# Reordered waits, conversions and loads in a fused attention, convolution and mixture FFN kernel; the first two weight chunks issued from two engines

**Profile.** How to read it: one execution, slowest core, us unless ns; L and a number is a source line. 1 busy time by engine, 2 the same in 40 slices (tenths; PEclk the granted TensorE clock), 3 DMA queues, 4 the chain that set the end, 5 groups by cost and what they waited for, 6 DMA issues and landing times.

```text
span 138.6 us, 1666 instructions
## 1 busy us (share of the span) xinstructions
PE 129.3 (93%) x624; PEld 106.8 (77%) x624; DVE 89.8 (65%) x144; ACT 52.2 (38%) x88; POOL 0.6 (0%) x6
## 2 busy tenths in 40 slices
PE   7999989999999199999994999999999999999992
PEld 7777869888987077887883788778888788898891
DVE  3749999974885989999303999999910207701231
ACT  4399048559735693550069750060000104200000
POOL 1000000000000000000000000000000000000000
PEclk9999999999999959999999599999999999999999
DMA  3999999966399007032998000000241000000233
GB/s 134 344 365 374 411 414 377 415 253 140 99 263 252 7 0 151 0 76 58 348 235 189 2 0 0 0 0 0 77 166 64 0 0 0 0 0 5 76 118 109
DMA packets 14423, 19.14 MB, mean 138 GB/s; under 512 B 9136, under 2 KB 9808, under 8 KB 13520
## 3 DMA queue, kind: packets, MB, share of 16 engines
q1 hardware_dynamic: 14416, 19.04, 43.0%
HBM read 14.84 MB, written 4.19 MB: 137 GB/s over the span
## 4 chain that ended last, share of the span: by engine, by line
PE 48%; DVE 22%; DMA 13%; ACT 8%; issue 5%; SPq 1%; DVEq 0%; ACTq 0%
PE bank L708 11%; PE bank L709 11%; PE bank L710 11%; DMA w_raw<-in_lora_up 4%; DMA spilled<-x 3%; DMA x_sb<-spilled 3%; PE bank L704 3%; PE bank L766 3%; DVE mask_sb L522 3%; PE bank L767 3%; PE bank L772 3%; DVE x L489 2%; DMA w_raw<-in_attn_w2t 2%; DVE s L461 2%; DVE s_lo L479 2%
## 5 line engine op out<-in xcount | busy, mean ns | idle before, releaser
L708 PE MATMUL bank<-z_hi_sb,ffn_hi 128*128 128x512 f32 (+1 forms) x36 | 14.1, 391 | 0.0
L709 PE MATMUL bank<-z_hi_sb,ffn_lo 128*128 128x512 f32 (+1 forms) x36 | 13.8, 384 | 0.0
L710 PE MATMUL bank<-z_lo_sb,ffn_hi 128*128 128x512 f32 (+1 forms) x36 | 13.7, 381 | 0.0
L565 DVE TENSOR_TENSOR x<-bank,x 128x512 f32<-128x512 f32 x7 | 4.7, 689 | 13.6 <-PE bank L710 13.6
L709 PE MATMUL bank<-s_hi,cond_lo_sb 128*128 128x512 f32 (+1 forms) x36 | 13.2, 366 | 0.0
L710 PE MATMUL bank<-s_lo,cond_hi_sb 128*128 128x512 f32 (+1 forms) x36 | 13.2, 366 | 0.0
L708 PE MATMUL bank<-s_hi,cond_hi_sb 128*128 128x512 f32 (+1 forms) x36 | 13.2, 366 | 0.0
L766 PE MATMUL bank<-z_hi_sb,down_hi 128*128 128x512 f32 x32 | 12.7, 397 | 0.0
L767 PE MATMUL bank<-z_hi_sb,down_lo 128*128 128x512 f32 x32 | 12.5, 390 | 0.0
L364 ACT CAST z_hi_sb<-mask_sb 128x512 fp32r<-128x512 f32 x8 | 5.0, 620 | 13.2 <-DVE mask_sb L522 13.2
L724 PEld LDWEIGHTS bank<-mix,x_sb 128*128 128x128 f32 x64 | 8.4, 191 | 0.4
(11 more groups left out here) (129 smaller groups left out, 258.5 us busy)
## 6 DMA issues: line engine op xcount, KB each, us to landing
x_sb<-in_x SPq DMA_DIRECT2D x8, 256.0 KB, 7.1
x<-in_x_t SPq DMA_DIRECT2D x2, 1024.0 KB, 9.3
spilled<-x SPq DMA_DIRECT2D x8, 256.0 KB, 2.8
x_sb<-spilled SPq DMA_DIRECT2D x8, 256.0 KB, 6.2
out<-x SPq DMA_DIRECT2D x7, 256.0 KB, 2.0
w_raw<-in_attn_w SPq DMA_DIRECT2D x4, 256.0 KB, 3.7
w_raw<-in_attn_w2t SPq DMA_DIRECT2D x4, 256.0 KB, 4.0
mask_sb<-in_mask SPq DMA_DIRECT2D x2, 512.0 KB, 6.3
```

What stands on the lines that cost most here:

```text
L565: nc.vector.tensor_tensor(x1[:, g, c, :], out_ps[c][:, :], x1[:, g, c, :], ALU.add).then_inc(out_ok, 1)
L708: pe.matmul(dst, lhs_hi, rhs_hi, start=first, stop=False)
L709: pe.matmul(dst, lhs_lo, rhs_hi, start=False, stop=False)
L710: return pe.matmul(dst, lhs_hi, rhs_lo, start=False, stop=last)
```

**Old kernel.**

| | before |
|---|---|
| time, median of 3 (us) | 141.39 (140.72 to 141.44) |
| profiled execution: time, span (us) | 140.42, 138.6 |
| mean granted TensorE clock | 0.975 |
| TensorE matmul busy | 129.3 us, 93% |
| VectorE busy | 89.8 us, 65% |
| ScalarE busy | 52.2 us, 38% |
| HBM read, written | 14.84 MB, 4.19 MB |

**Task.**

```python
def reference(x, cond_128, fside_S_0, ...):          # x: (32, 32, 512) float32
    # cond: a small gelu MLP on cond_128 gives softmax weights att over 8 kernels
    agg_w = einsum('bk,koi->boi', att, weight); agg_b = att @ bias_k
    c = einsum('boi,bih->boh', agg_w, x) + agg_b[:, :, None]
    # masked attention: 512 x 512
    attn = einsum('ds,td->st', w1, w2) * sparse_mask
    x = x + gelu(einsum('bds,st->bdt', c, attn) + b2)
    # grouped convolution, 9 taps, 4 groups, plus a context term and a bias
    z = conv1d(x, taps, padding=4, groups=4) + (cond_128 @ c_weight.T)[:, :, None] + fside_S_0[None, :, None]
    # FFN: base product and 8 low-rank experts mixed by a router
    base = einsum('bsi,oi->bso', z, W_org)
    coeffs = softmax(mean(z, 1) @ Wq.T @ lora_keys.T / sqrt(128))
    h = einsum('bsi,eir->bser', z, lora_down)
    return x + base + einsum('be,bser,ero->bso', coeffs, h, lora_up)
```

**Modification.**

- SyncE issues w2's chunk 0 first, and ScalarE issues w1's chunk 0 ahead of its own work.
- The Wq tile moves from the mask's buffer to the last quarter of s32, and its load behind that of the FFN weights. The zeros at the edges are written right after the masking.
- `regroup(0, 1)` and `regroup(0, 2)` are issued as their spills are done, and not after the last spill; the load of lora_up stands ahead of the last two spills of group 1.
- On ScalarE the one-hot copy moves ahead of the first gelu, half of the cast of lora_down ahead of `gelu(0, 2)`, and the Exp table is loaded ahead of the casts of lora_up.
- On VectorE the halves of lora_down, the edges, the bias and the halves of lora_up change places.
- On TensorE `cond` starts with its four bias matmuls; `y_pair` works two y chunks of group 1 together, terms with the low half of cond last; `conv` runs by terms over all four groups in place of group by group, low half of the input last; the router's scores come one chunk of h later.

```diff
@@ -129,7 +129,7 @@
         z32, edge32 = mask_sb, mask_sb
-        wq_sb = mask_sb[:, 0, :]
+        wq_sb = s32[:, 3, :]
         mix_prod = s32[:, 0:2, :].rearrange("p a (u o k) -> p (a u) o k", o=C, k=KC)
@@ -246,7 +246,7 @@
 
-            load_w(0)
+            sp.dma_start(w2_raw[:, 0, :], attn_w2t[0]).then_inc(w2_in[0], 16)
             sp.dma_start(small_sb[:, :], small).then_inc(small_in, 16)
@@ -264,11 +264,11 @@
             load_x(1)
-            sp.wait_ge(s_masked, Q)
-            sp.dma_start(wq_sb, wq).then_inc(wq_in, 16)
             sp.wait_ge(w2_hi_ok, Q - 1)
...
             sp.dma_start(ffn_raw[:, :, :], ffn_w).then_inc(ffn_in, 16)
+            sp.wait_ge(s_lo_ok, Q)
+            sp.dma_start(wq_sb, wq).then_inc(wq_in, 16)
             load_x1(1)
@@ -277,15 +277,18 @@
             spill(0, 2)
+            regroup(0, 1)
             spill(0, 3)
-            for n in range(1, Q):
-                regroup(0, n)
-
-            for n in range(Q):
-                spill(1, n)
+            regroup(0, 2)
+            regroup(0, 3)
+
+            spill(1, 0)
+            spill(1, 1)
             sp.wait_ge(down_hi_ok, Q)
...
             sp.dma_start(up_raw[:, :, :], lora_up).then_inc(up_in, 16)
+            spill(1, 2)
+            spill(1, 3)
             sp.wait_ge(main_hi_ok, Q)
@@ -375,6 +378,7 @@
 
+            act.dma_start(w1_raw[:, 0, :], attn_w1[0]).then_inc(w1_in[0], 16)
             act.wait_ge(ones_ok, 1)
@@ -405,34 +409,35 @@
 
+            act.wait_ge(const_in, 16)
+            nc.scalar.copy(flat(edge2)[2 * ER:P, :].rearrange("p (n b) -> p n b", b=BG),
+                           cpart("onehot", P, 2 * ER).unsqueeze(1).broadcast_to([P - 2 * ER, M * GROUPS, BG])).then_inc(onehot_ok, 1)
             act.wait_ge(ctx_step, 3)
...
             gelu(0, 1)
-            act.wait_ge(const_in, 16)
-            nc.scalar.copy(flat(edge2)[2 * ER:P, :].rearrange("p (n b) -> p n b", b=BG),
-                           cpart("onehot", P, 2 * ER).unsqueeze(1).broadcast_to([P - 2 * ER, M * GROUPS, BG])).then_inc(onehot_ok, 1)
+            act.wait_ge(down_in, 16)
+            hi_of_weight(down_raw, down_hi, down_hi_ok, (0, 1))
             gelu(0, 2)
...
             gelu(0, 3)
-            act.wait_ge(down_in, 16)
-            hi_of_weight(down_raw, down_hi, down_hi_ok, (0, 1))
-            act.wait_ge(ffn_in, 16)
             for q in range(Q):
...
             hi_of_main(0)
-            hi_of_weight(down_raw, down_hi, down_hi_ok, (2, 3))
             gelu(1, 0)
             gelu(1, 1)
+            hi_of_weight(down_raw, down_hi, down_hi_ok, (2, 3))
+            act.wait_ge(ffn_in, 16)
             hi_of_weight(ffn_raw, ffn_hi, ffn_hi_ok, (0, 1))
...
             gelu(1, 3)
+            load_table(ACT.Exp, 2)
             act.wait_ge(up_in, 16)
@@ -614,6 +619,8 @@
                 mask_chunk(q)
+            dve.wait_ge(s_masked, Q)
+            zero_edges()
             for q in range(Q):
@@ -624,37 +631,37 @@
             mix_group(1)
+            bias_group(1)
             residual(0, 0)
-            bias_group(1)
-            residual(0, 1)
             dve.wait_ge(conv_hi_ok, 2)
             nc.vector.tensor_tensor(conv_lo[:, :], conv_raw[:, 0, :], conv_hi[:, 0, :].bitcast(F32), ALU.subtract).then_inc(conv_lo_ok, 1)
-            residual(0, 2)
-            dve.wait_ge(keys_mm, 1)
-            zero_edges()
-            residual(0, 3)
+            residual(0, 1)
             for g in range(NG):
...
                                         conv_hi[0:2 * ER, 1, :].bitcast(F32), ALU.subtract).then_inc(conv_lo_ok, 1)
-            for q in range(Q):
-                lo_of_cond(1, q)
+            residual(0, 2)
             lo_of_weight(down_raw, down_hi, down_lo, down_hi_ok, down_ok, (0, 1))
+            residual(0, 3)
+            lo_of_cond(1, 0)
+            lo_of_cond(1, 1)
             second_edge(0)
+            lo_of_cond(1, 2)
+            lo_of_cond(1, 3)
             lo_of_edge(0)
...
             residual(1, 1)
-            lo_of_weight(down_raw, down_hi, down_lo, down_hi_ok, down_ok, (2, 3))
             transpose_z(0, 0)
...
             transpose_z(0, 3)
+            lo_of_weight(down_raw, down_hi, down_lo, down_hi_ok, down_ok, (2, 3))
             lo_of_z(0, 2)
             lo_of_z(0, 3)
+            sum_z(0)
             residual(1, 2)
-            sum_z(0)
             residual(1, 3)
@@ -662,14 +669,14 @@
             router(0)
+            dve.wait_ge(y_mm, 2 * Q)
+            lo_of_weight(up_raw, up_hi, up_lo, up_hi_ok, up_ok, range(Q))
             coef_to_rows(0)
...
             lo_of_main(1)
-            dve.wait_ge(y_mm, 2 * Q)
-            lo_of_weight(up_raw, up_hi, up_lo, up_hi_ok, up_ok, range(Q))
             for j in range(Q):
@@ -710,14 +717,15 @@
             def cond(g):
+
                 pe.wait_ge(bias_ok, g + 1)
+                for q in range(Q):
+                    if g:
+                        pe.wait_ge(cond_lo, q + 1)
+                    pe.matmul(cond_ps[q][:, :], ones_r[:, :], bias_rhs[:, g, :], start=True, stop=False)
                 pe.wait_ge(mix_ok, g + 1)
...
                 for q in range(Q):
-                    if g:
-                        pe.wait_ge(cond_lo, q + 1)
-
-                    pe.matmul(cond_ps[q][:, :], ones_r[:, :], bias_rhs[:, g, :], start=True, stop=False)
                     for u in range(TG):
@@ -726,6 +734,22 @@
                 return pe.matmul(y_ps[c][:, :], lhs[:, q, c * P:(c + 1) * P], rhs[:, q, :], start=first, stop=last)
+
+            def y_pair():
+                for n in range(2):
+                    pe.wait_ge(gelu_ok, n + 1)
+                for q in range(Q):
+                    pe.wait_ge(cond_hi, Q + q + 1)
+                    for c in CHUNKS[0:2]:
+                        y_terms(c, q, s_hi, cond_hi_sb, first=q == 0)
+                for c in CHUNKS[0:2]:
+                    for q in range(Q):
+                        y_terms(c, q, s_lo, cond_hi_sb)
+                for c in CHUNKS[0:2]:
+                    for q in range(Q):
+                        pe.wait_ge(cond_lo, Q + q + 1)
+                        mm = y_terms(c, q, s_hi, cond_lo_sb, last=q == Q - 1)
+                    mm.then_inc(y_mm, 1)
 
@@ -738,20 +762,25 @@
             def conv(g):
+                def dst(grp):
+                    return z_ps[g][grp][:, :].rearrange("p (m b) -> p m b", b=BG)
+
+                def cols(grp):
+                    return slice(grp * P, (grp + 1) * P)
+
+                for grp in range(GROUPS):
+                    pe.wait_ge(main_hi_ok, g * GROUPS + grp + 1)
+                    pe.matmul(dst(grp), conv_hi[:, 0, cols(grp)], conv_cols(main_hi, grp), start=True, stop=False)
+                    pe.matmul(dst(grp), conv_lo[:, cols(grp)], conv_cols(main_hi, grp), start=False, stop=False)
+                pe.wait_ge(edge2_ok, g + 1)
                 pe.wait_ge(edge_lo_ok, g + 1)
                 for grp in range(GROUPS):
-                    pe.wait_ge(main_hi_ok, g * GROUPS + grp + 1)
+                    pe.matmul(dst(grp), edge_w2[:, g, grp].rearrange("p s o -> p (s o)"), conv_cols(edge2, grp),
+                              start=False, stop=False)
+                    pe.matmul(dst(grp), conv_hi[:, 1, cols(grp)], conv_cols(edge, grp), start=False, stop=False)
+                for grp in range(GROUPS):
                     pe.wait_ge(main_lo_ok, g * GROUPS + grp + 1)
-                    dst = z_ps[g][grp][:, :].rearrange("p (m b) -> p m b", b=BG)
-                    cols = slice(grp * P, (grp + 1) * P)
-                    pe.matmul(dst, conv_hi[:, 0, cols], conv_cols(main_hi, grp), start=True, stop=False)
-                    pe.matmul(dst, conv_lo[:, cols], conv_cols(main_hi, grp), start=False, stop=False)
-                    pe.matmul(dst, conv_hi[:, 0, cols], conv_cols(main_lo, grp), start=False, stop=False)
-                    pe.matmul(dst, conv_hi[:, 1, cols], conv_cols(edge, grp), start=False, stop=False)
-                    if grp == 0:
-                        pe.wait_ge(edge2_ok, g + 1)
-                    pe.matmul(dst, edge_w2[:, g, grp].rearrange("p s o -> p (s o)"), conv_cols(edge2, grp),
-                              start=False, stop=True).then_inc(conv_mm, 1)
+                    pe.matmul(dst(grp), conv_hi[:, 0, cols(grp)], conv_cols(main_lo, grp), start=False, stop=True).then_inc(conv_mm, 1)
 
@@ -763,6 +792,7 @@
                 for q in range(Q):
+                    pe.wait_ge(down_ok, q + 1)
                     pe.matmul(h_ps[j][:, :], down_hi[:, q, cols], z_hi_sb[:, q, :], start=q == 0, stop=False)
@@ -887,16 +917,13 @@
             cond(1)
-            y_chunk(0)
-            y_chunk(1)
-            pe.wait_ge(cond_lo, 2 * Q)
+            y_pair()
             pe.wait_ge(conv_lo_ok, 3)
...
             y_chunk(3)
-            pe.wait_ge(down_ok, Q)
             pe.wait_ge(z_hi, GROUPS)
@@ -905,10 +932,11 @@
             pe.wait_ge(gelu_ok, 2 * Q)
+            h_hi_terms(2)
```

(11 more changed lines are left out.)

**Estimate beforehand.** TensorE, busy for 93% of the span, was taken as the bound. Gains of 0.4 + 0.7 + 4.0 + 3.4 = 8.5 us, less 0.4 us for late transposes, gave 141.4 - 8.1 = 133.3 us, range 131.3 to 136.6 us.

**Outcome.** The edit saved 3.8% of the run time.

| | before | after |
|---|---|---|
| time, median of 4 (us) | 141.41 (140.72 to 141.56) | 135.75 (134.93 to 136.13) |
| ratio, 95% interval | | 0.9624 (0.9545 to 0.9703) |
| profiled execution: time, span (us) | 140.42, 138.6 | 135.49, 133.7 |
| mean granted clock | 0.975 | 1.000 (0.987 in two of the four executions) |

The kernel is 5.7 us faster by the medians, and 4.9 us by the two spans.

A forecast was written before the change was run, and what follows sets the result against it.

The forecast's parts named there:

- the front: Start of the kernel: w2's chunk 0 no longer waits behind an issue, 0.4 us; bias matmuls fill TensorE's wait before `cond(0)`, 0.7 us.
- the convolution: Before the convolution: regroups 3 us sooner and a high-half start close TensorE's 3.05 us gap to under 1 us; 4.0 us gained.
- the router's term: Before the router's coefficients: earlier lora_up load and Exp table remove TensorE's 1.74 us idle and slow matmuls; 3.4 us gained.
- The late transposes: Before h: `conv` closes its four groups together, so z transposes start later and may leave h waiting; 0.4 us lost.
- The forecast way to slower: Regroups delay the last spill, late transposes open a wait before h with a clock fall: 142.4 us; chance of slower 0.04.

**Why the prediction was right in direction and range, and wrong on the front and the convolution.**

The prediction was 133.3 us with a range of 131.3 to 136.6 us; 135.75 us was measured. It forecast a gain of 8.1 us, and 5.7 us came. The main cause of the measured gain is the router's term: ahead of the router's coefficients TensorE had stood idle for 1.74 us and then run the next 5 us at a granted clock of 0.66. The load of lora_up was held in SyncE's list by spills whose data wasn't ready, and the Exp table load stood behind the casts of lora_up. With the load moved and the table loaded early, and nothing else, the kernel took 0.9654 (0.9532 to 0.9776) of the time before; the whole change takes 0.9624; and the change without these two edits takes 1.0126 (1.001 to 1.0241).

**The router, 3.4 us forecast: right.** The step was that the wait and the slow matmuls behind it both go. From the first matmul of h to that of the second convolution the kernel took 26.13 us before and 22.56 us after, 3.57 us less, and 22.55 us with the two router edits alone. Not foreseen was that the two edits are largely redundant: the table alone cut the wait to 0.33 us and this stage to 23.14 us (ratio 0.9821, 0.9721 to 0.9922), the load alone cut the wait to nothing and the stage to 22.56 us (0.9791, 0.9647 to 0.9935), and with either the clock stayed at 1.00 behind it. Nor was it foreseen how much the rest of the change leans on them: without them the wait was 5.08 us in the traced execution, the longest of four, in which the convolution, too, ran at half the clock.

**The convolution, 4.0 us forecast: the step that failed.** The step was that the regroups go out some 3 us sooner and the gap ahead of the convolution closes to under 1 us. The gap was 2.55 us after 3.05 us, and the convolution started at 48.52 us, not sooner than at 48.29 us. This is what the runs show of it.

- The first regroup was issued at 34.92 us in place of 36.02 us, 1.1 us sooner and not 3.
- The last spill (the store of a chunk of x1 to DRAM) decides, not the first regroup (the load that reads a chunk back in the new layout). Its transfer took 6.58 us, with one more regroup ahead of it, against 4.59 us before, and its residual on VectorE ran at 37.34 us in place of 36.10 us, as the new order puts two other steps ahead of it. The casts of the input began 1.27 us later. With that one regroup issued behind the last spill again they began 1.09 us sooner than in the kernel after. `regroup(0, 2)` did not move ahead of the last spill, contrary to the list of changes.
- Starting on the high half did gain what was expected of it: from the first cast to the first matmul 0.76 us passed, and 1.80 us before. It nearly made up for the late data, and no more.

What this stage gained, 1.46 us, is the clock: the convolution took 6.40 us before, with its first eight matmuls about 0.43 us apart, and 4.94 us after, all about 0.24 us apart. It isn't a firm gain, and it is in part luck. The forecast counted about 1.7 us of slow matmuls among what would go as the gap shrank to under 1 us. The gap stayed at 2.55 us, and the clock held all the same in the traced execution. Two of the four executions of the kernel after had a mean granted clock of 0.987, and were 0.5 to 1.2 us longer than the other two. Among the kernels with one or both of the router's edits, the mean clock was 1.000 in 2 of 12 executions with the old order of the convolution, and 0.998 or more in 7 of 12 with the new one; whether the order brings this about was not shown.

**The front, 1.1 us forecast: nothing came.** The steps were 0.4 us from the second issuing engine and 0.7 us from bias matmuls that fill TensorE's wait for the mix. Issuing w1's first chunk from ScalarE, next to w2's, freed 0.4 us of SyncE's list, but w1's first cast began at 4.22 us in place of 3.42 us, because the two chunks now travelled together. (The load of the small constants is issued 0.46 us earlier, too; it and w1's chunk were put back together, not apart.) The Trainium skill, page "DMA: Bandwidth & Descriptors", section "Issuing engines are not separate DMA queues", says that DMAs started by different engines run on the same 16 DMA engines and interleave, and that starting them concurrently saves only the issue time. The trace agrees: both chunks landed between 4.0 and 4.2 us, where they had landed at 3.4 and 4.2 us. With w1's chunk back on SyncE the cast began at 3.21 us, and the time could not be told from that of the kernel after.

The bias matmuls did fill the wait of 0.67 us, as forecast. But TensorE reached that point 0.84 us later than before (the last matmul of s began at 18.46 us, and at 17.62 us before), so the gain only paid this back. Of the 0.84 us, 0.1 us was the later start. The rest was the first four matmuls of s, which took 1.73 us, start to start, in place of 1.00 us. They ran at the lower of TensorE's two rates, 1.2 GHz. Whether the change brings this about is open: these four matmuls took 1.00 to 1.34 us in the traces of the four kernels built on the one before, and 1.73 to 1.87 us in those of the four built on the one after, one of which has w1's chunk put back on SyncE (1.84 us). That speaks against the second issuing engine as the cause, on one trace of each kernel; no other edit was tried for it.

**The late transposes, 0.4 us against: not seen.** TensorE had no wait for z in the kernel after; the y matmuls behind the convolution took 5.48 us and covered the transposes.

The forecast way to slower, that regroups ahead of the last spill delay it and late transposes open a new wait before h, was half right: the last spill's transfer took 2.0 us longer, and the convolution started no sooner. No new wait ahead of h came with it.

That the time fell into the range is thus owed to the router's 3.57 us, which was understood, and to the 1.46 us of the convolution, which was not. An estimate from the traced execution, 135.49 us plus these 1.46 us, is 137.0 us, past the range's end; the two executions with a mean clock of 0.987 took 136.01 and 136.13 us, inside it.

**What to carry to other kernels.**

An engine's issue list blocks in order: look for a transfer that is ready to go but stands behind one that waits for compute, and price it by what waits for its landing. When two edits shorten the same wait, don't add them up: here the load alone gave the traced stage all that both gave. When a store is split and read back, the last piece sets the end, so be wary of putting ahead of it what it doesn't need, transfers or VectorE work; here one regroup moved out of its way brought the data 1.1 us sooner, and in the time the intervals overlap.

**What the runs showed of the hardware.**

- TensorE's clock rose at different moments with the same work ahead of it. Sixteen warm-up records took 3.54, 3.62, 3.78 and 3.78 us in four kernels that share every instruction up to there. The matmuls of 512 columns behind them were about 0.43 us or 0.23 us apart, which are the levels of 1.2 and 2.4 GHz. The Trainium skill, page "TensorE: Matmul & The Clock Gate", section "Wait — 56ns, not 53.3ns?", gives 426.7 and 215.7 ns for them. The traces agree on the first (0.43 us) and show a little more for the second: 16 matmuls of h in the kernel before started 0.227 us apart on average. At the start the granted clock is shown as 1.00 for both, so there the spacing is what to read.
- The length of a wait alone did not tell what the clock did next. Before, 1.74 us ahead of the router's coefficients was followed by 0.66 over the next 5 us. With the regroup put back, 1.72 us ahead of the last y matmuls was followed by 1.00 over the stretches from 46 to 54 us. Ahead of the convolution, 2.55 us in the kernel after left it at 1.00, while 2.45 us with the router's edits taken back was followed by 0.50 over the stretch from 50 to 54 us, and 3.05 us before by 0.76. Behind 3.08 us, with the load alone, the two stretches showed 0.98 and 0.60:

```profile
46.00:50.00 4.00, 1.27 (x5) 1.11 (x6) 3.97 (x5) 3.06 (x6) 0.00 (x0) 0.98 0.02 6
50.00:54.00 4.00, 4.00 (x12) 3.08 (x11) 3.55 (x6) 2.34 (x5) 0.00 (x0) 0.60 0.38 82
```

- Two chunks of 256 KB issued at the same moment by two engines landed 0.2 us apart, 3.3 to 3.5 us later. Issued 0.44 us apart by one engine, the first landed 2.7 us after its issue, and the second 3.0 us after its own.
